# Keys and queries of five slabs by seven half-size products each pair, with weight sums on GpSimd

### Which function is being tuned?

```python
def attn(x):                    # x normalised, per sequence 2048 x 2048
    q = (x @ Wq.T).reshape(b, l, H, K) * K ** (-0.5)
    k = (x @ Wk.T).reshape(b, l, H, K)
    v = (x @ Wv.T).reshape(b, l, H, V)
    g = log_sigmoid(x @ Wg.T).reshape(b, l, H, K)
    # S = S * exp(g_t) + k_t v_t^T ;  y_t = q_t S
    return layernorm(y) @ Wo.T
x = x + 0.5 * ffn(layernorm(x))
x = x + attn(layernorm(x))
x = x + 0.5 * ffn(layernorm(x))     # ffn: x_q (int8 levels) @ w_q (-1, 0, 1), rescaled
```

### What was edited?

In slabs 3 to 7 the gate projection stays as it was. Keys and queries of a head are taken together as a 2 x 2 block product (two halves of the 2048 inputs; key and query columns; two halves of 256 rows) and computed by seven products of half the rows and half the inputs in place of eight. Their x operands are sums that VectorE makes once per slab; their weight operands T1 to T4 are made for each head by GpSimd, 128 x 1024 each. Three banks of 256 columns hold the partial sums; ScalarE copies four intermediate states (X1, X2, X5, X3) to SBUF, TensorE adds X1 and X2 into other banks by a product with the identity, and VectorE adds X5 and X3. The quantised input of the next P1 goes in halves of 1,024 columns through part of the output staging tile in heads 4 to 11. In P1 the operand sums move.

```diff
+    def paired(g):
+        return 3 <= g < NSL
...
-            return 48
+            return 64 if paired(phase[1]) else 48
...
-            i = min(range(4 if seven(phase) else 3), key=lambda i: used[i])
+            i = min(range(4 if seven(phase) or (phase[0] == "H" and paired(phase[1])) else 3), key=lambda i: used[i])
...
+        X1 = sb("X1", 256, F16, 2)
+        X2 = sb("X2", 256, F16, 2)
...
+        X5, X3 = (lsg[:].bitcast(F16)[:, i * 256:(i + 1) * 256] for i in range(2))
+        Q = lsg[:].bitcast(F16)[:, 512:1024]
+        stage = ostb[:, 3072:4096]
+        def lq(g, half, part):
+            return xTof(g)[:].rearrange("p (k i h s) -> p k i h s", k=2, h=2, s=256)[:, part, :, half, :]
+        def lsum(name):
+            return summed({"S2": 0, "S1": 1, "S4": 2, "S3": 3}[name])
+        def raw_weights(n, part, j):
+            return buf(n)[:, 0:6144].rearrange("p (k i c) -> p k i c", k=2, c=384)[:, part, :, j * 128:(j + 1) * 128]
+        def weight_sum(n, name):
+            if name == "T1":
+                return raw_weights(n, 0, 2).bitcast(F16)
+            at = {"T3": buf(n)[:, 6144:7168], "T2": buf(n)[:, 7168:8192],
+                  "T4": ostb[:, place(n) * 1024:(place(n) + 1) * 1024]}[name]
+            return at.bitcast(F16).rearrange("p (i c) -> p i c", c=128)
...
-            nb_sets += [("A", g + 1), ("L", g + 1), ("C", g)]
+            nb_sets += ([] if paired(g) else [("A", g + 1)]) + [("L", g + 1), ("C", g)]
...
+            def cross_half(g, c):
+                t, half = divmod(c, 2)
+                e.wait_ge(*VD.of("nb", "A", g, t, half))
+                e.dma_start_transpose(out=xTof(g)[:].rearrange("p (ic s) -> p ic s", s=SLAB)
+                                      [:, 8 * half:8 * half + 8, t * 128:(t + 1) * 128],
+                                      in_=stage).then_inc(*(XT[t].up("A", g, by=16) if half
+                                                            else XT[t].up("half", g, by=16)))
...
+            def weight_sums(g, h):
+                n = unit_of[("H", g), h]
+                b11, b12, b22 = raw_weights(n, 0, 1), raw_weights(n, 0, 2), raw_weights(n, 1, 2)
+                e.wait_ge(*landed(n))
+                e.tensor_tensor(weight_sum(n, "T3"), b22, b12, ALU.subtract).then_inc(*PD.up())
+                e.wait_ge(*PD.own())
+                e.tensor_tensor(weight_sum(n, "T1"), b12, b11, ALU.subtract).then_inc(*PD.up())
+                e.wait_ge(*PD.own())
+                e.tensor_tensor(weight_sum(n, "T2"), b22, weight_sum(n, "T1"), ALU.subtract
+                                ).then_inc(*PD.up("T2", g, h))
+            def last_weight_sum(g, h):
+                n = unit_of[("H", g), h]
+                if h < 3:
+                    e.wait_ge(*OD[place(n)].of(*slot_before["H", g][place(n)]))
+                e.wait_ge(*PD.of("T2", g, h))
+                e.tensor_tensor(weight_sum(n, "T4"), raw_weights(n, 1, 1), weight_sum(n, "T2"), ALU.subtract
+                                ).then_inc(*PD.up("T4", g, h))
...
+                if paired(g - 1):
+                    last_weight_sum(g - 1, 0)
+                    last_weight_sum(g - 1, 1)
+                    for h in range(2, H):
+                        weight_sums(g - 1, h)
+                        last_weight_sum(g - 1, h)
+                    continue
...
+            def paired_heads(g):
+                phase = ("H", g)
+                xt = xTof(g)
+                def half(n, k, b, moving, opens):
+                    for i in range(8):
+                        mm = e.matmul(bank(phase, k)[:, 0:256], b[:, i, :], moving[:, i, :],
+                                      start=opens and i == 0, stop=i == 7, skip_group_check=True)
+                    return mm
+                for h in range(H):
+                    n = unit_of[phase, h]
+                    G, U, W, V = range(4 * h, 4 * h + 4)
+                    e.wait_ge(*landed(n))
+                    open_bank(phase, G)
+                    for ic in range(NB):
+                        mm = e.matmul(bank(phase, G), buf(n)[:, ic * 384:ic * 384 + 128],
+                                      xt[:, ic * SLAB:(ic + 1) * SLAB], start=ic == 0, stop=ic == NB - 1)
+                    mm.then_inc(*TD.up("proj", g, h, 0))
+                    open_bank(phase, U)
+                    half(n, U, raw_weights(n, 0, 1), lq(g, 0, 0), True).then_inc(*TD.up("A11", g, h))
+                    open_bank(phase, W)
+                    half(n, W, raw_weights(n, 1, 1), lq(g, 0, 1), True)
+                    if h > 0:
+                        post(g, h - 1)
+                    else:
+                        e.wait_ge(*VD.of("S2", "L", g))
+                    e.wait_ge(*PD.of("T2", g, h))
+                    e.wait_ge(*SD.of("X1", g, h))
+                    half(n, U, weight_sum(n, "T2"), lsum("S2"), False).then_inc(*TD.up("S2", g, h))
+                    e.matmul(bank(phase, W)[:, 0:256], idenh[:], X1[:], start=False, stop=True, skip_group_check=True
+                             ).then_inc(*TD.up("A12", g, h))
+                    open_bank(phase, V)
+                    half(n, V, weight_sum(n, "T1"), lsum("S1"), True).then_inc(*TD.up("S1", g, h))
+                    if h == 0:
+                        e.wait_ge(*VD.of("S3", "L", g))
+                    e.wait_ge(*SD.of("X2", g, h))
+                    half(n, U, weight_sum(n, "T3"), lsum("S3"), False).then_inc(*TD.up("S3", g, h))
+                    if h >= 4:
+                        step(g, h // 4 - 1, h % 4)
+                    if h == 0:
+                        e.wait_ge(*VD.of("S4", "L", g))
+                    e.wait_ge(*SD.of("X5", g, h))
+                    half(n, V, raw_weights(n, 1, 2), lsum("S4"), False)
+                    e.matmul(bank(phase, V)[:, 0:256], idenh[:], X2[:], start=False, stop=True, skip_group_check=True
+                             ).then_inc(*TD.up("S4", g, h))
+                    e.wait_ge(*PD.of("T4", g, h))
+                    e.wait_ge(*SD.of("X3", g, h))
+                    half(n, U, weight_sum(n, "T4"), lq(g, 1, 1), False).then_inc(*TD.up("unit", n))
...
+            def key_sum(g, name):
+                before = ("P5", g - 1)
+                if name == "S1":
+                    for t in range(TPS):
+                        e.wait_ge(*XT[t].of("L", g))
+                        if not seven(before):
+                            e.wait_ge(*XT[t].of("C", g - 1))
+                if seven(before):
+                    e.wait_ge(*TD.of("fat", before, {"S1": 19, "S2": 23, "S4": 27, "S3": 27}[name]))
+                    for i in (4, 5) if name == "S3" else ():
+                        e.wait_ge(*OD[i].of(*slot_before["H", g][i]))
+                a, b, op = {"S1": (lq(g, 1, 0), lq(g, 1, 1), ALU.add),
+                            "S2": (lsum("S1"), lq(g, 0, 0), ALU.subtract),
+                            "S3": (lq(g, 0, 0), lq(g, 1, 0), ALU.subtract),
+                            "S4": (lq(g, 0, 1), lsum("S2"), ALU.subtract)}[name]
+                e.wait_ge(*VD.own())
+                e.tensor_tensor(lsum(name), a, b, op).then_inc(*VD.up(name, "L", g))
+            def quantise_half(g, c):
+                t, half = divmod(c, 2)
+                if half == 0:
+                    e.wait_ge(*XL[g % 2][t].of(g))
+                if c == 0:
+                    e.wait_ge(*OD[3].of(*slot_before["A", g][3]))
+                else:
+                    e.wait_ge(*(XT[t].of("half", g) if half else XT[t - 1].of("A", g)))
+                e.wait_ge(*VD.own())
+                e.tensor_scalar(stage.bitcast(F16), xs(g, t)[:, half * 1024:(half + 1) * 1024], sf["A"][:, t:t + 1],
+                                cb["A"][:, t:t + 1], ALU.mult, ALU.add).then_inc(*VD.up())
+                e.wait_ge(*VD.own())
+                e.tensor_scalar(stage.bitcast(F16), stage.bitcast(F16), -MAGIC, None, ALU.add
+                                ).then_inc(*VD.up("nb", "A", g, t, half))
...
+            def keys_first(g, h):
+                k2 = kt[h % 2][:].rearrange("p (t a c) -> p t a c", a=4, c=64)[:, 0:2, 0:4:3, :]
+                e.wait_ge(*SD.of("E2", g, h))
+                e.wait_ge(*TD.of("A12", g, h))
+                e.tensor_tensor(k2, bank(("H", g), 4 * h + 2)[:, 0:256].rearrange("p (t a c) -> p t a c", a=2, c=64),
+                                E2[:, 0:256].rearrange("p (t a c) -> p t a c", a=2, c=64), ALU.mult
+                                ).then_inc(*VD.up("ev", ("H", g), 4 * h + 2))
+            def keys_second(g, h):
+                k2 = kt[h % 2][:].rearrange("p (t a c) -> p t a c", a=4, c=64)[:, 2:4, 0:4:3, :]
+                e.wait_ge(*TD.of("unit", unit_of[("H", g), h]))
+                e.tensor_tensor(k2, bank(("H", g), 4 * h + 1)[:, 0:256].rearrange("p (t a c) -> p t a c", a=2, c=64),
+                                E2[:, 256:512].rearrange("p (t a c) -> p t a c", a=2, c=64), ALU.mult
```

(102 more changed lines are left out.)

### What does the profiler show before the change?

How to read it: one execution, slowest core, us unless ns; L and a number is a source line. 1 busy time by engine, 2 the same in 40 slices (tenths; PEclk the granted TensorE clock), 3 DMA queues, 4 the chain that set the end, 5 groups by cost and what they waited for, 6 DMA issues and landing times.

```text
span 3356.0 us, 48231 instructions; the slowest of 8 cores (3287.9 to 3356.0 us)
## 1 busy us (share of the span) xinstructions
PE 3207.4 (96%) x17052; PEld 1531.1 (46%) x17052; DVE 2227.8 (66%) x3999; ACT 718.1 (21%) x1290; POOL 58.0 (2%) x108
## 2 busy tenths in 40 slices
PE   2999999996899999999999999999999999999999
PEld 1444544442444444444544454444544445444544
DVE  6637668564685578846787477856788477826655
ACT  5412311021210222002221122102220122212210
POOL 0000000000000000000000000000000000000000
PEclk9999999998999999999999999999999999999999
DMA  9899779699586886776585765866677754755443
GB/s 278 186 217 201 156 162 266 208 211 132 153 231 194 213 228 188 210 215 179 162 224 176 221 177 164 232 193 198 176 196 214 216 164 161 216 156 163 131 157 139
DMA packets 347644, 643.04 MB, mean 192 GB/s; under 512 B 277664, under 2 KB 277696, under 8 KB 305936
## 3 DMA queue, kind: packets, MB, share of 16 engines
q1 hardware_dynamic: 332576, 546.36, 55.3%
q0 software_dynamic: 14832, 93.58, 16.3%
HBM read 573.82 MB, written 83.89 MB: 196 GB/s over the span
## 4 chain that ended last, share of the span: by engine, by line
PE 85%; DMA 5%; DVE 4%; SPq 4%; issue 2%; ACT 0%; another core or an unknown queue 0%; DVEq 0%; ACTq 0%; POOLq 0%
PE pj L850 35%; PE pj L719 31%; PE pj L771 11%; PE pT L771 3%; DMA ring<-wh 2%; SPq L494 2%; DMA ring<-wo 1%; DVE bnL L1007 1%; SPq L483 1%; DMA fw<-fw 1%; SPq L503 1%; PE pP L822 1%; PE pY L832 1%; PE pA L801 1%; PE pY L835 1%
## 5 line engine op out<-in xcount | busy, mean ns | idle before, releaser
L850 PE MATMUL pj<-xT,ring 128*128 128x512 bf16 x6144 | 1371.7, 381 | 34.6 <-DMA ring<-wh 34.0
L719 PE MATMUL pj<-ring,xT 128*128 128x512 bf16 (+1 forms) x4864 | 1062.1, 380 | 13.9 <-DMA ring<-wo 5.7
L850 PEld LDWEIGHTS pj<-xT,ring 128*128 128x128 bf16 x6144 | 591.4, 98 | 719.1 <-issue 49.8
L719 PEld LDWEIGHTS pj<-ring,xT 128*128 128x128 bf16 (+1 forms) x4864 | 475.1, 98 | 585.1 <-issue 23.9
L1050 DVE TENSOR_TENSOR_SCAN Cs<-rest_s,lsg 128x512 f32<-128x512 bf16 x128 | 156.6, 1224 | 326.6 <-ACT lsg L1439 326.3
L771 PE MATMUL pj<-ring,xT 128*128 128x512 fp8e4 x1152 | 263.3, 379 | 1.0 <-DVE res L1206 0.9
L1436 ACT ACTIVATE lsg<-pj 128x512 f32<-128x512 f32 x128 | 76.4, 597 | 723.0 <-PE pj L850 714.9
L771 PE MATMUL pj<-ring,nb 128*128 128x512 fp8e4 x864 | 198.3, 379 | 4.8 <-DVE ost L1213 4.2
L771 PEld LDWEIGHTS pj<-ring,xT 128*128 128x128 f16 x1152 | 111.0, 98 | 134.3 <-issue 5.7
L1427 ACT CAST vy<-pY 128x512 bf16<-128x512 f32 x128 | 75.0, 586 | 437.2 <-PE pY L835 411.8
L1091 DVE TENSOR_TENSOR qt<-pj,E 128x512 bf16<-128x512 f32 x128 | 88.4, 691 | 108.4 <-PE pj L850 108.4
(11 more groups left out here) (166 smaller groups left out, 2774.9 us busy)
## 6 DMA issues: line engine op xcount, KB each, us to landing
ring<-s_h SPq DMA_DIRECT2D x102, 1536.0 KB, 7.4
ring<-s_v SPq DMA_DIRECT2D x28, 2048.0 KB, 8.4
ring<-s_o SPq DMA_DIRECT2D x28, 2048.0 KB, 10.6
ring<-s_t SPq DMA_DIRECT2D x48, 1024.0 KB, 6.7
ring<-wh POOLq DMA_DIRECT2D x26, 1536.0 KB, 19.3
ring<-s_f SPq DMA_DIRECT2D x36, 1024.0 KB, 6.1
s_h<-ring SPq DMA_DIRECT2D x16, 1536.0 KB, 19.5
out<-ost SPq DMA_DIRECT2D x92, 256.0 KB, 5.4
```

The lines of the kernel that those rows point to most:

```text
L719: return e.matmul(bank(phase, k), xt[:, ic * SLAB + t * 128:ic * SLAB + (t + 1) * 128], buf(n)[:, ic * 512:(ic + 1) * 512], start=ic == 0, ...
L850: mm = e.matmul(bank(phase, 3 * h + j), buf(n)[:, ic * 384 + j * 128:ic * 384 + (j + 1) * 128], xt[:, ic * SLAB:(ic + 1) * SLAB], start=ic ...
```

### What were the times without the change?

| | |
|---|---|
| time, median of 3 runs | 3331.51 us (3326.12 to 3523.92) |
| profiled execution, its own time | 3357.57 us |
| its span, slowest core | 3356.0 us (cores: 3287.9 to 3356.0) |
| TensorE (PE) busy | 3207.4 us, 96% |
| VectorE (DVE) busy | 2227.8 us, 66% |
| ScalarE (ACT) busy | 718.1 us, 21% |
| GpSimd (POOL) busy | 58.0 us, 2% |
| granted TensorE clock, by core | 0.985 to 0.998 |
| products of stage H (L850) | 6144 of 128 x 512, 1371.7 us of busy time |

### What was predicted before the run?

TensorE bounds the heads, 11.37 us each; GpSimd and VectorE excluding each other makes 9 + 4.5 = 13.5, say 13 us, 1.6 over today's period, 130 us over 80 heads: 3,460 us, range 3,285 to 3,590.

### Faster or slower?

The edit cost 14.6% of the run time.

The changed kernel took 3,895.5 us in the median (3,787 to 4,074) beside 3,328.8 us for the kernel before. In two of its four runs the cores of one die had a lower granted clock and the kernel took 3,949 and 4,074 us, so every ratio in this document compares undisturbed runs alone. That ratio is 1.1456, 95% interval 1.1285 to 1.1628: the kernel is 14.6% slower. Slower was forecast, but 3,460 us, and the range ended at 3,590.

What follows compares the result with a forecast made beforehand.

Steps and rivals of the forecast that it cites:

- the mechanism: Heads: likeliest case, GpSimd's weight sums and VectorE's operations with two SBUF inputs keep each other out, about 13 us per head.
- the price of a sum: GpSimd's four weight sums per head: 1.35 us each as lower bound, twice that a guess; 5.4 to 10.8 us per head.
- the gain: TensorE's products in the heads: half price for half the columns, 0.65 us less per head, 52 us over 80 heads.
- the term for the exclusion: Heads: GpSimd 9 plus VectorE 4.5 us, less partial overlap, say 13 us; 1.6 us over today's period, 130 us over 80.
- it fits, with under 2 us of slack: VectorE's waits per head, 1.84, 0.59 and 0.89 us, shrink by 0.65 and still hold split evictions, new sum and quantising.
- the stage borders: Between stages: only a few us lost per slab, named only in the case where GpSimd and VectorE overlap freely.
- its opposite case: Heads: GpSimd and VectorE overlap freely, sums stay under 2.6 us; about 3,290 us, not slower; no chance of its own given.

### Why the prediction had the direction but missed the size

**Main cause.** GpSimd's four weight sums per head and VectorE's operations with two inputs in SBUF, or in a fast form, exclude each other: one waits until the other's instruction has ended, and VectorE's delays stop TensorE. (A fast form is one like the two quantising steps, with one input in SBUF, which take 0.55 and 0.43 us for 1,024 elements where others take 0.69 for 512.) With the sums cut to 16 elements, TensorE reading the raw weights in their place, and everything else kept, the kernel was 4.9% over the kernel before in place of 14.6%, and 341 of the 471 us added in the heads of five slabs went. With the quantising in the heads left out as well, the same cut took off 319 us. With the sums added alone to the kernel before, it was 5.4% slower (1.0505 to 1.0570).

**Right: the mechanism.** The prediction took mutual exclusion as its likeliest case. In the trace the scan of 1.22 us lasts 3.14 us beside GpSimd and ends 1.09 us after GpSimd's operation; an 8-element subtraction lasts 2.08 us; operations that read PSUM and SBUF stay at 0.68 us. The Trainium skill, "SBUF — State Buffer", section "Who interferes with whom", says that a VectorE instruction with two SBUF inputs contends with a GpSimd instruction that reads SBUF, and that the one that comes second is blocked fully; these rows agree. In four places, each at the start of a slab of the kernel before with the sums added, a VectorE operation was held longer than that, through up to three sums in a row (a scan of 1.22 us took 9.07).

**Right: the price of a sum.** It was bounded at 1.35 to 2.7 us and taken as about 2.25. Unhindered it took 2.12 us, and on average 2.16 to 2.33. The Trainium skill, "GPSIMD Engine Reference", section "3.1 Elementwise — side-by-side cycle accounting", gives 4,497 ns for 2,048 fp32 elements, half of which is 2.25 us as an estimate; the rows for 1,024 elements of bf16 agree to about 6%.

**Right in part: the gain.** Half-width products at half price, 0.65 us less per head, was the forecast. A product of 256 columns took 0.109 us and one of 512 took 0.216. With the sums and the quantising left out, steady heads took 10.8 us in place of 11.4. Over fifteen periods of the last slab, though, only 2.8 us came, 0.2 per head: the early heads gain 0.3 us, and every fourth takes 12.0 us, as TensorE waits there 1.0 to 1.3 us for VectorE before the state products.

**Wrong: the term for the exclusion.** It was sized as a sum of busy times, 9 us of GpSimd and 4.5 us of VectorE, 13 us per head, 1.6 us over the old period. Measured were 17.4 us per head, 6.3 over the old period: 341 / 75 = 4.5 us of it went with the sums, 95 / 75 = 1.3 with the quantising, and 0.5 stayed with both left out. The 4.5 us of VectorE also lacked the quantising steps, which GpSimd holds up although they read one SBUF input. With the sums added alone to the kernel before, a head period grew by 167.7 / 75 = 2.2 us. That is near the forecast 1.6, but in part by luck: 34 of those 75 periods did not grow at all, and the twenty that grew most hold 130 of the 167.7 us, where the sum of busy times would lengthen every head. A sum of busy times only bounds throughput. Here GpSimd was not the limit: it was busy 8.48 us of a 19.2 us head and idle before each first sum, waiting for weights. What counted, by the traces, was where its sums fell; no run moved them in time to show it by itself. They start when a head's weights land, 1549.90 below, and run for 8.9 us, beside VectorE's dependent run of small steps. The timelines of GpSimd, VectorE, ScalarE and TensorE in one head of the changed kernel show it:

```profile
1549.90 2.12 POOL L678 TENSOR_TENSOR ring<-ring 128x1024 f16<-128x1024 bf16 x1 [11.02 <-DMA ring<-s_h]
1552.17 2.12 POOL L680 TENSOR_TENSOR ring<-ring 128x1024 f16<-128x1024 bf16 x1
1554.42 2.12 POOL L682 TENSOR_TENSOR ring<-ring 128x1024 f16<-128x1024 bf16 x1
1556.68 2.12 POOL L691 TENSOR_TENSOR ost<-ring 128x1024 f16<-128x1024 bf16 x1
```

```profile
1550.93 1.37 DVE L1155 TENSOR_SCALAR ost<-res,sfA,cbA 128x1024 f16<-128x1024 bf16 x1 [3.77 <-DMA xT<-ost]
1552.41 2.15 DVE L1158 TENSOR_SCALAR ost<-ost 128x1024 f16<-128x1024 f16 x1
1554.48 0.41 DVE L1268 TENSOR_TENSOR qt<-pj,E 128x256 bf16<-128x256 f32 x1
1554.82 1.87 DVE L1289 TENSOR_TENSOR qt<-lsg,E 128x256 bf16<-128x256 f16 x1
1556.61 0.41 DVE L1253 TENSOR_TENSOR kt<-pj,E 128x256 bf16<-128x256 f32 x1
1557.13 1.96 DVE L1300 TENSOR_TENSOR qt<-qt,smx 128x256 bf16<-128x256 bf16 x1
```

```profile
1556.78 0.60 ACT L1675 ACTIVATE lsg<-pT 128x512 f32<-128x512 f32 x1 [9.46 <-DVE qt L1289]
```

```profile
1557.17 3.57 PE L923 MATMUL pj<-xT,ring 128*128 128x256 bf16 x16 [5.33 <-DVE kt L1253]
```

Four VectorE operations that take 0.55, 0.43, 0.28 and 0.42 us undisturbed take 1.37, 2.15, 1.87 and 1.96; that is 5.7 us lost in one pass, three of them ahead of the key eviction for which TensorE waits 5.33 us. The short operations suffer most, as each can wait for a whole sum. When TensorE resumes, its sixteen products take 3.57 us and not 1.91: the granted clock was 1.00 in the 3.8 us before the wait and 0.50 in the 3.6 us after it, the lower of its two levels (1.2 of 2.4 GHz). So an idle stretch is paid for again.

**Wrong: "it fits, with under 2 us of slack".** This was said of VectorE's waits, which were to take in the quantising by halves, with no term for the time that the single staging tile is occupied. VectorE waits for the tile's crossing, 3.77 us above. It had filled the tile at 1536.90, but SyncE issued the crossing at 1543.33, behind the crossing of the decayed keys, which VectorE finished at 1541.30, and a weight load; it landed some 7.5 us after issue. With GpSimd's sums cut, removing the quantising as well took another 95 us off the heads. With the sums left in full, removing the quantising gave 116 us, so it is the smaller part either way.

**Wrong: the stage borders.** The forecast of 3,460 us had no term for them, and its opposite case put them at "a few us per slab". The new operand sum S3 waits for an output store to leave its tile; the first head of four slabs took 22 to 24 us in place of 10.4 even without sums and quantising, 50 us in all. The traces' balance in the heads is 341 us for the exclusion, 95 us for the staging and 35 us for the rest, where the 50 us of the borders stand against a gain of 15 us.

### What carries over to other kernels?

An idle GpSimd isn't free for arithmetic on SBUF when VectorE has a chain of two-input or fast-form operations that others wait for: count for each such operation up to one whole GpSimd instruction, and at times up to three, rather than adding busy times, or give the work a place where VectorE reads PSUM, or is idle. When a tile is shrunk to make room, follow the DMA that frees it through its queue, with what stands ahead of it and what that waits for. A saving of 0.65 us in a head of 11.4 us leaves no room for a new wait of 2 us.

### What did the runs show of the hardware?

The delay does not grow with the VectorE operation: a subtraction of 8 elements, 0.16 us alone, took 2.08 us, as it waited out a GpSimd sum of 1,024 elements. It can be more than one sum: a scan of 1.22 us took 9.07 us while three sums ran back to back. GpSimd is held up too, 2.12 us becoming up to 3.09 us beside a scan. The second quantising step, with one SBUF input, was held as well (0.43 us became 2.15), while the statistics of y, with one SBUF input of 512 elements, and the masking of the scores, with one input in PSUM, stayed at 0.69 us or less. A two-input operation with one input in PSUM never exceeded 0.694 us in 128 instances where the sums ran in five slabs. A crossing of 128 x 1,024 took 7.5 us from issue to landing with the weight load ahead of it.
